# The experts' outputs combined at the head of the second attention's program

### Which function is being tuned?

```python
x = x + tanh(g_xattn[0]) * L0_xattn(ctx, layernorm(x), mask)   # 8 heads of 64
x = x + tanh(g_ffn[0])   * L0_ffn(layernorm(x))                # 16 experts, and a shared one
x = x + tanh(g_xattn[1]) * L1_xattn(layernorm(x), ctx, ctx)    # 16 heads of 8
x = x + tanh(g_ffn[1])   * L1_ffn(layernorm(x))                # ternary weights, 8-bit rounding

# L0_ffn, its end: the experts' outputs go back to the tokens they were taken from
flat = zeros((b * s, d)).at[flat_idx].add(eo.reshape(-1, d))
shared = einsum('bsf,df->bsd', gelu(gs) * us, Ws_d)
return flat.reshape(b, s, d) + shared

# L1_xattn
scores = einsum('bthd,bshd->bhts', q @ wq.T + wq_b, k @ wk.T + wk_b) / sqrt(8)
return (softmax(scores) @ (v @ wv.T + wv_b)) @ wo.T + wo_b

# L1_ffn, its weights
scale = 1 / mean(abs(w));  wq = clip(round(w * scale), -1, 1)
```

### What was edited?

The combination is no longer a program of its own. Its turns, sums, additions and moments stand at the head of the second attention's program: the turned outputs use score banks 0 and 1, the sums banks 2 and 3. Into its steps are put work for the first tiles of the attention: normalising, turning and copying out of tiles 0 and 1, the projection and spread keys of tile 0, the normalising of tile 2, and the making and turning of the ternary weights. The filler products at the head and those of tile 0 go, and one fewer call stands before tile 1. The loops then begin at later steps. The first program ends with an exponential on one column, and the buffers that the combination reads are kept for the whole kernel.

```diff
+        kv_home = sb("kv_home", [P, 4 * HP * P + 4 * H0 * (DH0 + 1)])
+        p_home = sb("p_home", [P, 4 * HP * P + 4 * HP * DH0 + HP * P + 8 * D])
+        sel_w = sb("sel_w", [P, NT, E * CAP])
         moe = ExitStack()
...
-
-        kv_home = sb("kv_home", [P, 4 * HP * P + 4 * H0 * (DH0 + 1)], at=moe)
         q_home = sb("q_home", [P, 9 * INNER], at=moe)
-        p_home = sb("p_home", [P, 4 * HP * P + 4 * HP * DH0 + HP * P + 8 * D], at=moe)
         xnT_all = sb("xnT_all", [P, NT, P], at=moe)
-        sel_w = sb("sel_w", [P, NT, E * CAP], at=moe)
...
-        first_half(nc, locals())
         with moe:
-            combine(nc, locals())
+            first_half(nc, locals())
         attention_ffn(nc, locals(), o_tiles)
...
             for i in range(7, SHARED + E):
                 gelu(i)
+
+            nc.scalar.activation(table[:], neghalf[:, 0:1], ACT.Exp)
...
-def combine(nc, v):
...
 def attention_ffn(nc, v, o_tiles):
...
-    BUSY = {0: 3, 1: 3, 2: 2, 3: 1, 9: 5, 13: 2}
+    BUSY = {1: 2, 2: 2, 3: 1, 9: 5, 13: 2}
...
+        turned = sb("turned", [P, 2, 3, P])
...
+        turn_done, turn_ready, sum_done, x_summed, rooted = (
+            sem(n) for n in ("turn_done", "turn_ready", "sum_done", "x_summed", "rooted"))
+        sum_stats, sum_moments, sum_root = next_norm(nc, v, ph, "c")
...
+            for t in range(NT):
+                sum_root(pool, t).then_inc(rooted, 1)
+                if t in (0, 1, 6):
+                    pool.wait_ge(rooted, t + 1)
+                    normalise(min(t, 2), t % 2)
+                if t == 10:
+                    spread_keys(0, 0)
             pool.wait_ge(ready, 1)
-            for s in range(NT + 13):
+            pool.wait_ge(rooted, NT)
+            for s in range(3, NT + 13):
...
-                if exists(s - 3, NT):
+                if s >= 4 and exists(s - 3, NT):
                     spread_keys(s - 3, (s - 3) % 2)
...
+            def turn_outputs(t, tp):
+                wait(pe, turn_ready, t - 1)
+                for b in range(2):
+                    nc.tensor.transpose(p_s[:, tp, b * P:(b + 1) * P], eo_T[:, 2 * t + b].rearrange("p e c -> p (e c)"),
+                                        ident[:])
+                nc.tensor.transpose(p_s[:, tp, 2 * P:3 * P], sel_w[:, t, :], ident[:]).then_inc(turn_done, 1)
+
+            def add_up(t, tp):
+                wait(pe, x_summed, t - 1)
+                for i in range(2):
+                    nc.tensor.matmul(p_s[:, 2 + tp, 0:D], h_sh[:, i, t, :], ws_t[:, 4 + i, :], start=(i == 0), stop=False,
+                                     skip_group_check=True)
+                pe.wait_ge(turn_ready, t + 1)
+                for b in range(2):
+                    last = nc.tensor.matmul(p_s[b * S:(b + 1) * S, 2 + tp, 0:D], turned[:, tp, 2, b * S:(b + 1) * S],
+                                            turned[:, tp, b, :], start=False, stop=True, skip_group_check=True)
+                last.then_inc(sum_done, 1)
...
-            busy(nc, p_s[:, 0, 0:256], ident[:], v["wq_a"][:, 0:256], 7)
+            for s in range(NT + 1):
+                if exists(s, NT):
+                    turn_outputs(s, s % 2)
+                if exists(s - 1, NT):
+                    add_up(s - 1, (s - 1) % 2)
+                if s in (2, 4):
+                    turn_context(s // 2 - 1)
+                if s in (6, 9):
+                    turn_input(s // 3 - 2, s // 3 - 2)
+                if s == 8:
+                    project(0, 0)
+                if s in (10, 12):
+                    turn_ternary(s // 2 - 5)
+            pe.wait_ge(x_summed, NT)
+            pe.wait_ge(turn_ready, NT)
             pe.wait_ge(zeroed, 3)
-            for s in range(NT + 12):
+            for s in range(1, NT + 12):
                 if s >= NT + 2:
                     wait(pe, shifted, NT)
                     busy(nc, p_s[:, 0, 0:256], ident[:], v["wq_a"][:, 0:256], 3)
-                if exists(s - 1, 2):
-                    turn_ternary(s - 1)
                 if s == 3:
                     pe.wait_ge(tern_out, 2)
-                if exists(s, NT):
+                if s >= 2 and exists(s, NT):
                     turn_context(s)
-                if exists(s - 1, NT):
+                if s >= 2 and exists(s - 1, NT):
                     project(s - 1, (s - 1) % 2)
                 if exists(s - 3, NT):
                     mix(s - 3, (s - 3) % 2, 1)
                 if exists(s - 11, NT):
                     turn_hidden(s - 11)
-                if exists(s, NT):
+                if s >= 2 and exists(s, NT):
                     turn_input(s, s % 2)
                 if exists(s - 6, NT):
                     up(s - 6, s % 2)
...
+            def outputs_out(t, tp):
+                act.wait_ge(turn_done, t + 1)
+                wait(act, sum_done, t - 1)
+                nc.scalar.copy(turned[:, tp].rearrange("p i k -> p (i k)"), p_s[:, tp, 0:3 * P]).then_inc(turn_ready, 1)
...
-            act.wait_ge(zeroed, 3)
-            for s in range(NT + 11):
-                if s == 2:
+            for t in range(NT):
+                outputs_out(t, t % 2)
+                if t in (2, 4):
+                    context_out(t // 2 - 1, t // 2 - 1)
+                if t in (6, 9):
+                    input_out(t // 3 - 2, t // 3 - 2)
+                if t == 8:
+                    act.wait_ge(zeroed, 3)
+                    projections_out(0, 0)
+                if t == 10:
                     ternary_out(0, w1_t[:])
-                if s == 3:
+                if t == 12:
                     ternary_out(1, w2_t[:].rearrange("p c k -> p (c k)"))
+            for s in range(2, NT + 11):
                 for first, end in GROUPS:
...
-            step = Steps(dve, tern_chain)
             w_nats = (nat_1[:].rearrange("p c d -> p (c d)"), nat_2[:])
-            step(nc.vector.reciprocal(wscale[:], wmean[:]))
-            for i in range(2):
-                last = nc.vector.tensor_scalar(tern[:, i, :], w_nats[i], wscale[:, i:i + 1], MAGIC, ALU.mult, ALU.add)
-            step(last)
-            step(nc.vector.tensor_scalar(tern[:], tern[:], MAGIC, 1.0, ALU.subtract, ALU.min))
-            nc.vector.tensor_scalar(tern[:], tern[:], -1.0, None, ALU.max).then_inc(tern_ready, 1)
+
+            def add_outputs(t, tp):
+                dve.wait_ge(sum_done, t + 1)
+                nc.vector.scalar_tensor_tensor(xs[:, t, :], p_s[:, 2 + tp, 0:D], gates[:, 2:3], xs[:, t, :],
+                                               ALU.mult, ALU.add).then_inc(x_summed, 1)
+
+            for s in range(NT + 2):
+                if exists(s - 2, NT):
+                    sum_moments(dve, s - 2, s % 2)
+                if exists(s, NT):
+                    add_outputs(s, s % 2)
+                if exists(s - 1, NT):
+                    sum_stats(dve, s - 1, (s - 1) % 2, x_summed)
+
+                if s == 2:
+                    nc.vector.reciprocal(wscale[:], wmean[:]).then_inc(tern_chain, 1)
+                if s in (3, 4):
+                    dve.wait_ge(tern_chain, s - 2)
+                    nc.vector.tensor_scalar(tern[:, s - 3, :], w_nats[s - 3], wscale[:, s - 3:s - 2], MAGIC, ALU.mult, ALU.add)\
+                        .then_inc(tern_chain, 1)
+                if s == 5:
+                    dve.wait_ge(tern_chain, 3)
+                    nc.vector.tensor_scalar(tern[:], tern[:], MAGIC, 1.0, ALU.subtract, ALU.min).then_inc(tern_chain, 1)
+                if s == 6:
+                    dve.wait_ge(tern_chain, 4)
+                    nc.vector.tensor_scalar(tern[:], tern[:], -1.0, None, ALU.max).then_inc(tern_ready, 1)
```

More of the change, by code:

```diff
@@ L1183, in turn_expert @@
         nc.vector.transpose(w_T[:, ep, 4 + i, :], w_d[:, i, e].rearrange("p k c -> p (k c)")).then_inc(w_turned, 1)
-def combine(nc, v):
[L1188 to L1221, removed]
-                for i in range(2):
[L1223 to L1231, removed]
-                if exists(s, NT):
-                    front(s, s % 2)
-                if exists(s - 1, NT):
[L1235 to L1253, removed]
-                if exists(s, NT):
-                    add(s, s % 2)
-                if exists(s - 1, NT):
-                    row_stats(dve, s - 1, (s - 1) % 2, x_new)
@@ L1260, in attention_ffn @@
 def attention_ffn(nc, v, o_tiles):
     xs, cs, moments, neghalf, ident, quad = (v[n] for n in "xs cs moments neghalf ident quad".split())
+    eo_T, sel_w, h_sh, ws_t = (v[n] for n in "eo_T sel_w h_sh ws_t".split())
     cols, rows, w_c, gates, b1row, w1_t, w2_t, wmean, nat_1, nat_2 = (
```

### Where does the old version spend its time?

The page is one execution under the profiler, slowest core; times in us unless marked ns, Lnnn a source line. Parts: engine busy times, 40 slices in busy tenths (PEclk is TensorE's granted clock), DMA queues, the critical chain, the costliest instruction groups (busy, mean ns, idle before and its releaser), DMA issues. The chain is left out here.

```text
span 451.7 us, 10847 instructions
## 1 busy us (share of the span) xinstructions
PE 408.4 (90%) x3690; PEld 295.2 (65%) x3690; DVE 335.8 (74%) x957; ACT 262.0 (58%) x524; POOL 229.5 (51%) x388
## 2 busy tenths in 40 slices
PE   4698999999999999999899999977888879798877
PEld 4345666666666666776478887755666666666666
DVE  3779888888889999883648864544488849879584
ACT  1266777777777777765432223306677767975542
POOL 3455756666666666550200002544588759667521
PEclk8689999999999999998999999969999989988899
DMA  5999999000000000000000000000000000000001
GB/s 169 251 120 124 126 128 113 2 2 2 1 1 2 2 1 2 1 3 0 2 0 1 0 1 1 1 0 1 2 1 2 4 1 1 14 3 14 13 25 35
DMA packets 61285, 13.29 MB, mean 29 GB/s; under 512 B 51489, under 2 KB 60593, under 8 KB 61233
## 3 DMA queue, kind: packets, MB, share of 16 engines
q1 hardware_dynamic: 59776, 11.94, 20.0%
q10 hardware_dynamic: 1328, 0.66, 0.5%
q0 software_dynamic: 128, 0.00, 0.0%
HBM read 11.55 MB, written 1.05 MB: 28 GB/s over the span
## 5 line engine op out<-in xcount | busy, mean ns | idle before, releaser
L395 POOL TENSOR_TENSOR a_rn<-a_ssq,neghalf 128x8 f32<-128x8 f32 x48 | 79.0, 1653 | 25.4 <-DVE a_ssq L961 21.0
L961 DVE TENSOR_REDUCE a_ssq<-q_home 128x8 f32<-128x512 f32 x48 | 32.3, 673 | 9.8 <-ACT q_home L762 9.5
L1690 DVE TENSOR_REDUCE b_mx<-b_s 128x16 f32<-128x1024 f32 x16 | 19.5, 1222 | 23.6 <-PE b_s L1449 23.6
L57 PE MATMUL b_s<-wq_a,ident 128*128 128x256 f32 x106 | 33.0, 460 | 3.8 <-PEq L1191 2.8
L484 PE MATMUL a_x<-wkv_a,a_kvT 128*128 128x512 f32 x64 | 35.2, 632 | 0.5 <-ACT a_kvT L755 0.5
L91 POOL TENSOR_TENSOR moments<-moments,eps_row 128x1 f32<-128x1 f32 x32 | 6.2, 195 | 56.2 <-DVE moments L86 56.2
L768 ACT ACTIVATE kv_home<-a_x,maskcol 128x512 f32<-128x512 f32 x32 | 21.9, 684 | 17.8 <-PE a_x L484 17.8
L1356 POOL TENSOR_TENSOR b_k<-b_ksb,quad 128x256 f32<-128x256 f32 x32 | 19.1, 619 | 21.7 <-ACT b_ksb L1596 21.6
L57 PEld LDWEIGHTS b_s<-wq_a,ident 128*128 128x128 f32 x106 | 23.5, 236 | 7.7 <-issue 3.0
L411 POOL TENSOR_TENSOR a_yr<-a_ymv,eps_row 128x1 f32<-128x1 f32 x16 | 3.1, 192 | 40.6 <-DVE a_ymv L1004 40.6
L980 DVE TENSOR_REDUCE a_mx<-a_s 128x4 f32<-128x512 f32 x32 | 21.9, 685 | 1.6 <-PE a_s L510 1.5
(11 more groups left out here) (288 smaller groups left out, 1208.5 us busy)
## 6 DMA issues: line engine op xcount, KB each, us to landing
w_gu<-in_L_ffn_Wg_dram SPq DMA_DIRECT2D x4, 512.0 KB, 9.4
w_gu<-in_L_ffn_Wu_dram SPq DMA_DIRECT2D x4, 512.0 KB, 11.5
w_d<-in_L_ffn_Wd_dram SPq DMA_DIRECT2D x8, 256.0 KB, 8.3
out_dram<-xs SPq DMA_DIRECT2D x8, 128.0 KB, 1.8
xs<-in_x_dram SPq DMA_DIRECT2D x1, 640.0 KB, 11.3
cs<-in_ctx_dram SPq DMA_DIRECT2D x1, 640.0 KB, 11.4
wkv_a<-in_L_xattn_Wkv_dram SPq DMA_DIRECT2D x1, 512.0 KB, 7.9
nat<-in_L_ffn_w_dram SPq DMA_DIRECT2D x2, 256.0 KB, 3.2
```

The source lines that it names most:

```text
L57: nc.tensor.matmul(bank, weights, moving, start=True, stop=True)
L395: nc.gpsimd.tensor_tensor(rn[:, tp, i, :], ssq[:, tp, i, :], neghalf[:, 0:H0], ALU.pow)\
L961: nc.vector.tensor_reduce(ssq[:, tp, i, :], sq[:, i, :].rearrange("p (h d) -> p h d", h=H0), AX.X, ALU.add).then_inc(reduced, 1)
L1690: nc.vector.tensor_reduce(mx[:, tp], s4, AX.X, ALU.max).then_inc(maxed, 1)
```

### How fast was the old version?

| | before |
|---|---|
| median of 3 runs | 451.96 us (450.45 to 452.37) |
| the profiled execution, own time | 453.46 us |
| its span in the trace | 451.7 us |
| PE busy | 408.4 us (90%), 3690 matmuls |
| DVE busy | 335.8 us (74%) |
| ACT busy | 262.0 us (58%) |
| POOL busy | 229.5 us (51%) |
| mean granted TensorE clock | 0.958 of full speed |

### What was expected?

Where the change acts, the kernel was taken as a chain, not a full engine. 12.2 - 2.8 = 9.4 us plus 1.3 us gives 10.7 us: 452.0 - 10.7 = 441.3 us, range 437.5 to 445.5.

### Faster or slower?

Run time went down by 2.5%.

| | before | after |
|---|---|---|
| median | 451.2 us (449.52 to 452.37, 4 runs) | 441.0 us (439.66 to 441.52, 4 runs) |
| ratio | 1 | 0.9753, 95% interval 0.9717 to 0.9789 |
| span of the profiled execution | 451.7 us | 438.8 us |
| mean granted clock of it | 0.958 | 0.973 |

A forecast was written before the change was run, and what follows sets the result against it.

The forecast's parts named there:

- The first scores 9.4 us earlier: Between combination and second attention: 12.2 us of serial stretch removed, less 2.8 us of added work, brings first scores 9.4 us earlier.
- the whole stretch of 12.2 us: From the combination's last addition (294.26) to the first attention tile's scores (306.47): 12.2 us, to be taken apart.
- The charge: In the combination: TensorE's added contexts, inputs, ternary weights and projection lengthen it by 2.8 us; other engines' share should hide.
- The combination's length of 20.8 us: From its first transposes to the last residual addition, the combination runs for 20.8 us, paced by TensorE.
- The second term, 1.3 us in the refill: Behind the first scores: loading the exponential's table, 1.28 us, before the program starts saves another 1.3 us of the filling pipeline.
- its lower bound: Lower end of the forecast range, 437.5 us, set by ternary copies leaving the loop.
- the serial stretch: Between last addition and first scores: GpSimd's roots, program change, 14 fillers for 6.03 us, first tile's preparation; 12.2 us in all.
- The clock, the strongest way to a slower kernel: In the combination: new gaps hold TensorE at the lower rate, adding about 20 us, some 462 us; slower given 0.03.
- An earlier start reaches the end: In the attention loop: order and waits stay the same, so a start earlier by 10.7 us should reach the end.

### Why was the prediction right?

**The main cause** is that the first tiles' preparation left the serial path between the combination's last addition and the first attention tile's scores. Counted from the combination's first transposes, the changed kernel starts the row maximum of the third tile's scores (called "at the third tile" below) 11.25 us earlier than the kernel before. With the preparation of the first three tiles alone moved back behind the combination, in the merged program, it lost 7.63 us of this, and its ratio to the kernel before went from 0.9753 to 0.9927. The forecast was 441.3 us and the time is 441.0.

**The first scores 9.4 us earlier: right, 9.91 us.** The forecast took the whole stretch of 12.2 us between the last addition and the first scores away and charged 2.8 us for the work put into the combination. The stretch became 0.06 us. The charge was set a little high: the combination grew by 2.24 us. The forecast had read the turns and the projection where they followed one another in the kernel before. Between the combination's steps a context's or an input's turn added 0.11 us, a ternary weight's turn 0.44 and the projection 0.94. ScalarE, VectorE and GpSimd did hide their share. The combination's length of 20.8 us in the forecast runs to the start of its last addition, to the end it is 21.18; the sum does not use it.

**The second term, 1.3 us in the refill: right in size, wrong in cause.** The forecast put the whole term on the load of the exponential's table, at its full 1.28 us. The lead did grow by 1.34 us from the first scores to the third tile, but the load is only a part. With the load put back before the first exponential, and nothing else changed, the third tile fell back by 0.48 us, since most of the load ran beside the second tile's products. The traces put the remaining 0.86 us on the second ternary weight, which left the loop. Its turn stood ahead of the second tile's projection: there ScalarE came to the load 3.41 us after the start of the first scores, and 2.97 us after it in the kernel with the load put back, a gain of 0.44 us. TensorE's wait for its copy made 0.40 us more. These two points are read from the traces and were not run by themselves. The forecast had the ternary copies only as a reason for its lower bound, so that this term met its size is luck.

**The fillers were named as part of the serial stretch; alone they gave next to nothing.** With only the 14 fillers taken out of the kernel before, the first scores came 1.18 us earlier and no gain shows in the time (ratio 1.0012, 0.9979 to 1.0046): the ternary weights and the preparation chain stood behind them, at the lower clock.

**The clock, the strongest way to a slower kernel, went the other way.** The forecast's fear was that the combination, with work put between its steps, would run at the lower clock. It ran at a granted clock of 1.00, and the stretch of about 0.72 behind it is gone. What the lower clock had cost was inside the 12.2 us, and the sum did not name it. With the preparation behind the combination, filling TensorE's wait with 14 products brought 1.43 us at the third tile, and the ratio went from 0.9927 to 0.9863, two intervals that overlap. What is left to the changed kernel, 6.20 us at the third tile, is put down mostly to the chain itself; a part at the lower clock is still in it, as the first scores there ran in 1.16 us against 0.69, and no run parts the two further. The Trainium skill, in "TensorE: Matmul & The Clock Gate", Part 1, has the gate pass half the clock after idleness and the full clock after sustained work; the same 14 products in 6.03 us after an idle of 2.83 us and in 3.29 us after one of 0.19 us agree.

**An earlier start reaches the end: right.** The lead of 11.25 us at the third tile was 11.33 us at the tenth; the ratio is worth 11.1 us, and the medians differ by 10.2.

**What stays open.** With the tiles' preparation behind the combination, the merged kernel still led the one before by 3.62 us at the third tile. The program boundary, the ternary arithmetic and turns, the fillers and the table share it; only the fillers (1.18 us in the kernel before) and the table (0.48 us in the changed one) were measured by themselves.

### What carries over to other kernels?

When a stage ends in one tile's chain through several engines before the next can stream, put that tile's chain between the steps of the stage before: here the price was only what the pacing engine got (2.24 us), and the first scores came 9.91 us earlier net of it. Look at what else waits behind a filler or a table load before giving it its own duration: 14 fillers of 6.03 us brought the first scores forward by 1.18 us when taken away alone, with no gain in the time, and a load of 1.28 us cost 0.48 us. A gap on TensorE was paid twice here where the clock was low behind it, once as a wait and once in the products behind it (1.06 against 0.61 us for the same ones).

### What did the runs show of the hardware?

With only the 14 fillers taken out of the kernel before, TensorE's idle at the head of the second attention's program grew from 2.83 to 3.95 us, and the mean granted clock from 294 to 306 us was 0.72, as before. What followed the idle then took nearly twice its time: the projection's last line 1.06 against 0.61 us. The same shows where the first tiles' preparation was moved behind the combination, after an idle of 3.3 us: 1.06 us for that line, and 1.16 against 0.69 us for the scores. So the fillers, which in the kernel before ran in 6.03 us in place of 3.29, had been paying for the full clock of the projection behind them.

In the kernel with the table's load put back before the first exponential, the load took 1.28 us. It began 0.01 us after ScalarE's last copy (which ran from 297.90 for 0.56 us), and the exponential began 0.02 us after its end (298.47, 299.77). The Trainium skill, in "ScalarE: Activation LUTs", What ACT_TABLE_LOAD costs, puts 1.28 us on the load and a drain of 1.38 us with it for every switch; the load agrees, but no drain of that size shows before or after it here, and the measurement decides.
